# Graph attention on one core: Q's chunks start right behind those of keys and values

**Profile.** One profiled execution on the slowest core, in us unless ns is written; L12 is line 12 of the kernel. 1 busy time (PEld: TensorE's weight loads), 2 busy tenths in 40 slices (PEclk: granted clock), 3 DMA queues, 4 the chain that ended last, 5 costly groups with the idle time before them and its releaser, 6 DMA issues.

```text
span 2036.4 us, 45034 instructions
## 1 busy us (share of the span) xinstructions
PE 1535.0 (75%) x10440; PEld 1275.7 (63%) x10441; DVE 1487.5 (73%) x3833; ACT 1388.7 (68%) x3716; POOL 1521.9 (75%) x1617
## 2 busy tenths in 40 slices
PE   7688878878787777777777677778777778776785
PEld 6566666666665665666666566656665556665664
DVE  5577878878787777777677767767777776777676
ACT  5478777777786666666667667666666666666673
POOL 7777777777777777777777777777777777777774
PEclk9989999989999889888888989887888988889887
DMA  9668666666666666665656666565565655556552
GB/s 302 203 187 230 178 172 178 175 178 181 173 181 177 177 167 175 172 167 169 171 164 170 172 167 172 163 175 166 168 172 167 168 169 171 169 167 173 168 173 76
DMA packets 283970, 356.66 MB, mean 175 GB/s; under 512 B 145997, under 2 KB 180508, under 8 KB 283707
## 3 DMA queue, kind: packets, MB, share of 16 engines
q0 software_dynamic: 76288, 207.72, 35.4%
q1 hardware_dynamic: 206842, 145.79, 25.8%
q10 hardware_dynamic: 576, 0.26, 0.0%
HBM read 337.62 MB, written 15.97 MB: 174 GB/s over the span
## 4 chain that ended last, share of the span: by engine, by line
PE 26%; issue 20%; DVE 20%; POOL 13%; DMA 10%; DVEq 8%; SPq 2%; ACT 0%; POOLq 0%; ACTq 0%
PE psW L760 14%; POOL kv L608 13%; DMA kv<-kv_table,src_idx 9%; DVEq L306 6%; DVE msg L1160 6%; DVE acc L1183 5%; PE psE L739 5%; DVE prod L1143 3%; PE psT L723 3%; DVEq L1183 2%; PE psF L731 2%; DVE score L1148 1%; PE psE L683 1%; DMA attr<-in_edge_attr_dram 1%; PE psQ L749 1%
## 5 line engine op out<-in xcount | busy, mean ns | idle before, releaser
L608 POOL DMA_INDIRECT kv<-kv_table,src_idx x1568 | 1485.1, 947 | 480.9 <-issue 413.8
L760 PE MATMUL psW<-msg,hot 128*128 128x136 f32 x3224 | 544.3, 319 | 430.5 <-DVE msg L1160 426.9
L760 PEld LDWEIGHTS psW<-msg,hot 128*128 128x128 f32 x3224 | 467.0, 216 | 478.9 <-issue 457.0
L1134 DVE TENSOR_TENSOR prod<-kv,psE 128x512 f32<-128x512 f32 (+1 forms) x403 | 274.1, 680 | 360.0 <-issue 163.3
L899 ACT ACTIVATE hot<-iota,local 128x128 f32<-128x128 f32 x1612 | 508.7, 386 | 0.0
L739 PE MATMUL psE<-w_e,attrT 128*128 128x128 f32 x3224 | 503.9, 303 | 0.0
L739 PEld LDWEIGHTS psE<-w_e,attrT 128*128 128x128 f32 x3224 | 425.3, 206 | 107.2 <-issue 107.2
L921 ACT ACTIVATE psW<-clipped 128x32 f32<-128x32 f32 x403 | 81.0, 201 | 539.1 <-DVE clipped L1154 523.8
L1183 DVE TENSOR_TENSOR acc<-psW,acc 64x136 f32 x806 | 238.0, 295 | 106.8 <-PE psW L760 97.6
L723 PE MATMUL psT<-ident,attr 128*128 128x128 f32 x1612 | 283.4, 305 | 24.7 <-DMA attr<-in_edge_attr_dram 23.0
L904 ACT ACTIVATE hot<-hot,one 128x512 f32<-128x512 f32 x403 | 291.0, 722 | 13.1
(11 more groups left out here) (120 smaller groups left out, 550.2 us busy)
## 6 DMA issues: line engine op xcount, KB each, us to landing
attr<-in_edge_attr_dram SPq DMA_DIRECT2D x403, 256.0 KB
kv<-kv_table,src_idx POOLq DMA_INDIRECT x1568
early_xT<-kv_table SPq DMA_DIRECT2D x1536, 1.0 KB
q_near<-q_table SPq DMA_DIRECT2D x403, 32.0 KB
kv_table<-kv SPq DMA_DIRECT2D x12, 512.0 KB, 5.0
q_table<-q_stage SPq DMA_DIRECT2D x12, 384.0 KB, 3.3
hot<-in_x_dram SPq DMA_DIRECT2D x12, 256.0 KB, 5.1
xT<-in_x_dram SPq DMA_DIRECT2D x8, 384.0 KB
```

What stands on the lines that cost most here:

```text
L608: nc.gpsimd.indirect_dma_start(out=kv[:, g % RINGS, t, :], out_offset=None, in_=kv_table, in_offset=bass.IndirectOffsetOnAxis(ap=src_idx[: ...
L760: last = nc.tensor.matmul(psW[:, g % 2, 0:MW], hot[:, g % HOTS, t, :], msg[:, g % MSGS, t, :], start=(t == 0), stop=(t == TILES - 1))
L1134: last = nc.vector.tensor_tensor(tiles[:, 0:n, :], kv[:, u, 0:n, 0:dim], edges[:, 0:n, :], ALU.mult)
```

**Old kernel.**

| what | value |
|---|---|
| time, median of 3 (lowest to highest) | 2038.0 us (2037.06 to 2039.45) |
| profiled execution: its own time, its span | 2038.18 us, 2036.4 us |
| busy: PE, DVE, POOL, ACT | 1535.0, 1487.5, 1521.9, 1388.7 us |
| POOL's gathers of kv_table (L608) | 1568, 947 ns each; idle before them 480.9 us, of it "issue" 413.8 us |
| sums of messages (L760, PE) | 3224 matmuls, 544.3 us busy, 430.5 us idle before them |
| mean DMA rate | 175 GB/s |
| granted TensorE clock, mean | 0.889 of full speed |

**Reference program.**

```python
Qh, Kh, Vh = h @ WQ, h @ WK, h @ WV          # 6250 x 128 each, as (N, 8, 16)
Eh = edge_attr @ WE                          # 206250 x 128, as (E, 8, 16)
score = einsum('ehd,ehd,ehd->eh', Kh[src], Qh[dst], Eh) * 0.25
score = exp(clip(score, -5, 5))
wV = segment_sum(Vh[src] * score[:, :, None], dst)
Z  = segment_sum(score, dst)
out = layernorm(x + (wV / (Z[:, :, None] + 1e-6)).reshape(N, 128))
```

**Change tried.** Q's first chunk waits only for the last chunk of keys and values. The turn of `place_cols` moves behind Q's chunk 2, and the four turns of `local_rows` move behind Q's chunks 5, 8, 10 and 11, one in each, through the two PSUM banks that the projections of the early groups use. The last early projection moves from chunk 10 to chunk 12. The one store of the feature rows becomes four, behind Q's stores of chunks 3 to 6, and the first four loads of `attr` move from chunk 10 of keys and values to Q's chunks 8 to 11. SyncE waits until `kv_table` is stored before it stores Q. Group 15's gather waits for the four stores and for the fourth turn.

```diff
-PROJECT_AT = (0, 1, 3, 4, 6, 7, 9, 10)
+PROJECT_AT = (0, 1, 3, 4, 6, 7, 9, 12)
+COLUMNS_AT = 2
+LOCAL_AT = (5, 8, 10, 11)
+FEATURES_AT = (3, 4, 5, 6)
+ATTRS_AT = 8
+FEATS_AT = 11
...
+    def copied_turns(n):
+        return n + 1 - (n >= CH + COLUMNS_AT)
+    def turn_of(c):
+        return c if c < CH else CH + PROJECT_AT[c - CH]
...
-                elif c == CH - 3:
-                    for g in range(ATTRS):
-                        load_attr(g)
-            sp.wait_ge(feat_lo, 1)
-            sp.dma_start(near_table.rearrange("(c p) f e -> p c f e", p=P), feat_rows).then_inc(near_stored, 16)
+            for i in range(KV_STAGES):
+                sp.wait_ge(kv_stored[i], 16 * len(range(i, CH, KV_STAGES)))
             for c in range(CH):
-                if c == 3:
+                if c == 4:
                     sp.wait_ge(places_ok, 1)
...
-                elif c == 8:
-                    sp.wait_ge(near_stored, 16)
+                elif c == FEATS_AT:
+                    sp.wait_ge(near_stored, 16 * GC)
                     for k in range(2):
                         load_feats(k)
...
+                if c in FEATURES_AT:
+                    i = FEATURES_AT.index(c)
+                    if i == 0:
+                        sp.wait_ge(feat_lo, 1)
+                    sp.dma_start(near_table[i * P:(i + 1) * P, :, :], feat_rows[:, i, :, :]).then_inc(near_stored, 16)
+                if ATTRS_AT <= c < ATTRS_AT + ATTRS:
+                    load_attr(c - ATTRS_AT)
...
                 if g == RINGS - SPARE:
-                    pool.wait_ge(near_stored, 16)
-                    pool.wait_ge(unturned, 1)
+                    pool.wait_ge(near_stored, 16 * GC)
+                    pool.wait_ge(local_tr, TILES)
...
+            def free_turn(n):
+                if n - 2 == CH + COLUMNS_AT:
+                    pe.wait_ge(places_ok, 1)
+                elif n >= 2:
+                    pe.wait_ge(xT_ok, copied_turns(n - 2))
+            def turn_local(t, n):
+                if t == 0:
+                    pe.wait_ge(prep, 9)
+                free_turn(n)
+                for c in range(GC):
+                    last = nc.tensor.transpose(psX[n % 2][:, c * P:(c + 1) * P],
+                                               local_rows[:, c, t * P:(t + 1) * P], ident[:, :])
+                last.then_inc(local_tr, 1)
...
             kv_products(CH - 1)
-            turn_local()
-            pe.wait_ge(unturned, 1)
-            turn_columns()
+            pe.wait_ge(feat_lo, 1)
             pe.wait_ge(w_in, 32)
             for c in range(CH):
                 q_products(c)
-                if c in PROJECT_AT:
+                if c == COLUMNS_AT:
+                    turn_columns(CH + c)
+                elif c in LOCAL_AT:
+                    turn_local(LOCAL_AT.index(c), CH + c)
+                else:
                     early = CH + PROJECT_AT.index(c)
                     turn_nodes(early)
...
+            def copy_local(t, n):
+                act.wait_ge(local_tr, t + 1)
+                nc.scalar.activation(local[:, t, :], psX[n % 2][:, 0:G], ACT.Copy).then_inc(xT_ok, 1)
...
-            copy_turned()
             first_part(0)
             for c in range(CH):
-                if c in PROJECT_AT:
+                if c in LOCAL_AT:
+                    copy_local(LOCAL_AT.index(c), CH + c)
+                elif c in PROJECT_AT:
                     early = CH + PROJECT_AT.index(c)
                     copy_x(early)
...
-            dve.wait_ge(turned, 2)
-            nc.vector.tensor_copy(place_rows[:, :], psQ[0:3, 0, 0:G]).then_inc(places_ok, 1)
-            dve.wait_ge(places_ok, 1)
+            dve.wait_ge(feat_lo, 1)
             after_first(0)
             for c in range(CH):
...
+                if c == COLUMNS_AT:
+                    dve.wait_ge(columns_tr, 1)
+                    nc.vector.tensor_copy(place_rows[:, :], psX[(CH + c) % 2][0:3, 0:G]).then_inc(places_ok, 1)
```

More of the change, by code:

```diff
@@ L231, in graph_attention_layernorm @@
         near_stored = sem("near_stored")
-        turned = sem("turned")
-        unturned = sem("unturned")
+        columns_tr = sem("columns_tr")
+        local_tr = sem("local_tr")
         places_ok = sem("places_ok")
@@ L637, in _, with turn_columns @@
             pe.wait_ge(const_ready, 1)
[L639 to L649, removed]
+            def free_turn(n):
[11 more added lines that the diff above has]
+                last.then_inc(local_tr, 1)
+            def turn_columns(n):
                 pe.wait_ge(prep, 12)
+                free_turn(n)
                 for c in range(GC):
-                    last = nc.tensor.matmul(psQ[0:3, 0, c * P:(c + 1) * P], place_cols[:, c, :], ident[:, :],
+                    last = nc.tensor.matmul(psX[n % 2][0:3, c * P:(c + 1) * P], place_cols[:, c, :], ident[:, :],
                                             start=True, stop=True)
-                last.then_inc(turned, 1)
+                last.then_inc(columns_tr, 1)
             def turn_nodes(c):
@@ L661, in turn_nodes @@
                     pe.wait_ge(kv_in[c - CH], TILES * 16)
-                if c >= 2:
-                    pe.wait_ge(xT_ok, c - 1)
+                n = turn_of(c)
+                free_turn(n)
                 for i in range(chunk_windows(c) if c < CH else TILES):
@@ L668, in turn_nodes @@
                         nodes = x_last if c == CH - 1 else kv[:, c - CH, i, dim:2 * dim]
-                    last = nc.tensor.transpose(psX[c % 2][:, i * P:(i + 1) * P], nodes, ident[:, :])
+                    last = nc.tensor.transpose(psX[n % 2][:, i * P:(i + 1) * P], nodes, ident[:, :])
                 last.then_inc(x_tr, 1)
             def kv_products(c):
-                pe.wait_ge(xT_ok, c + 1)
+                pe.wait_ge(xT_ok, copied_turns(turn_of(c)))
                 if c == 0:
@@ L825, in copy_x @@
                         act.wait_ge(kv_mm, products_of(c - 1))
[L826 to L832, removed]
+                nc.scalar.activation(to, psX[turn_of(c) % 2][:, 0:n], ACT.Copy).then_inc(xT_ok, 1)
+            def copy_local(t, n):
+                act.wait_ge(local_tr, t + 1)
+                nc.scalar.activation(local[:, t, :], psX[n % 2][:, 0:G], ACT.Copy).then_inc(xT_ok, 1)
             def copy_kv(c):
@@ L935, in _ @@
             act.wait_ge(bias_ok, 3)
-            act.wait_ge(unturned, 1)
+            act.wait_ge(xT_ok, copied_turns(2 * CH - 1))
             act.wait_ge(w_in, 32)
```

**Estimate beforehand.** POOL's gathers were taken to pace the kernel almost from end to end. About 2.0 us off their start, partly given back at group 15, left about 1 us of gain: 2037.2 us, range 2033.5 to 2042.0.

**Outcome.** About level: a run takes 0.15% less time than it did.

The changed kernel took 2034.85 us (median of 22 runs, 2032.76 to 2037.75), the kernel before, run beside it, 2038.33 us (22 runs, 2035.46 to 2041.44). The ratio is 0.9985 with a 95% interval of 0.9979 to 0.9991, that is 3.1 us less (1.8 to 4.3). The profiled execution took 2035.28 us with a span of 2033.5 us.

What follows compares the result with a forecast made beforehand.

Steps and rivals of the forecast that it cites:

- POOL paces the kernel at 1.25 us for each gather: Main loop: one gather every 1.25 us without a hole, 1568 taking 1960 us; engines behind POOL have time to spare.
- The gathers begin 2.0 us earlier, as attr and the feature store leave the queues: First gather of kv_table: it idled 2.30 us against a normal pause of 0.3, so about 2.0 us come off.
- Group 15 gives the gain back, since the fourth turn comes at 84 to 85 us: Group 15's gathers wait for the fourth turn behind Q's chunk 11; in full this returns 2 us, about 1 us kept.
- Nothing else holds POOL: Main loop: it should start two or three us earlier, so no other wait delays POOL's gathers.
- The strongest way to the other side: feature pieces and attr crowd Q's stores: Q's stores: chunk 11 6 us later, group 15 holding gathers until about 91 us, 2043 us; slower by over 0.2% 0.17.

**Why the prediction was right.**

The prediction was 2037.2 us, within 0.2% of before. The time fell by 0.15%, to 2034.85 us: inside the range, with a gain of 3.1 us where about 1 us was forecast. That it fell inside the range is in part luck. The gathers' start gave 0.7 us less than was reckoned, group 15 took nothing back where 1 us had been set aside, and a wait for the loop that the change removed was not in the sum.

The main cause: the gathers start earlier (48.45 instead of 49.75 us) and the loop, which starts at 100.38 instead of 103.22 us, no longer holds them at group 20, where they had waited 0.76 us beyond the usual pause. Of the 2.35 us by which group 20's first gather comes earlier (108.57 instead of 110.92 us) these two make 2.06. Behind it stands a race: up to about 600 us two chains run side by side, POOL's gathers at one every 1.25 us and the main loop, which the gathers may lead only by a limited number of groups, and the later of them sets when the last gather starts; the end follows 23.2 to 23.9 us later in all eight traces. That the later chain decides was shown by holding them up: 8.0 us of extra work for POOL alone cost 6.1 us, 11.7 us for VectorE in the loop alone cost 8.8 us, and both together cost 8.8 us, not the sum. That the change needs the move of the turns is shown: with the transfers moved alone the ratio was 1.0002 (0.9993 to 1.0011), against 0.9985 (0.9979 to 0.9991) with both. That it needs the move of the transfers too is likely, but not shown by the time: with the turns moved alone it was 0.9995 (0.9986 to 1.0004), which overlaps.

Point by point:

- *POOL paces the kernel at 1.25 us for each gather.* Held: 1568 gathers, 0.946 us each with 0.30 us between. But the prediction went on that the other engines have time to spare, so that Q's earlier start was worth nothing by itself and only POOL's start counted. That step failed. Until 590 us VectorE never waited for a gather, so the loop ran at its own pace, 11.7 us put into it cost 8.8 us, and the kernel before itself lost 0.76 us waiting for it.
- *The gathers begin 2.0 us earlier, as attr and the feature store leave the queues.* The direction was right, the size was 1.30 us: 0.84 us of idle time stayed where 0.30 was assumed. The table's last store went out at 40.39 instead of 41.62 us, as SyncE no longer spent 3.13 us on issuing attr in front of it, and the gathers began 8.1 us behind it in both kernels; so in this pair an earlier issue came off, not a faster landing. With attr's loads put back in front of the last stores of the table, the gathers began at 50.68 us, so attr is enough to account for it; the part of the feature store was not run by itself. One run fits less well: with the transfers moved alone the gathers began at 49.53 us, only 0.2 us earlier than before.
- *Group 15 gives the gain back, since the fourth turn comes at 84 to 85 us.* This term was mis-sized. The turn was done by about 81.2 us, and the gathers came to group 15 at 83.47 us without a wait. The sum charged the turns' own time in full and had chunk 11 at 84 us, 4.7 earlier than before; it came at 79.7, 9.0 earlier, so that the turns ahead of it delayed Q by little, if at all. The wait itself is real: with the turns moved alone chunk 11 came at 86.14 us, the fourth turn ended at 87.64, and the gathers lost 0.97 us there.
- *Nothing else holds POOL.* In the kernel before, group 20 had waited 1.06 us for the loop, 0.76 us more than the usual pause; the row was at hand and was not put into the sum. In the changed kernel that wait is gone.
- *The strongest way to the other side: feature pieces and attr crowd Q's stores.* It happened, at another place: Q's last store left 6.3 us earlier but took 9.49 us to land instead of 6.59, and of 6.3 us the loop kept 2.8. With attr's loads put back alone, the near rows could be loaded 7.0 us behind that store instead of 9.7. In the changed kernel it did not reach the fourth turn. With the transfers moved alone, where Q gains nothing, the loop began 2.6 us later than before and the gathers lost 3.6 us at group 20.

The rest stays open. Near 596 and 632 us the gathers of the changed kernel waited 1.54 us for the loop, and those of the kernel before did not. This was not the loop's start but its pace. TensorE's timeline has the products of edges of group 0 and group 115, first before:

```profile
98.65 1.77 PE L739 MATMUL psE<-w_e,attrT 128*128 128x128 f32 x8
...
594.44 1.16 PE L739 MATMUL psE<-w_e,attrT 128*128 128x128 f32 x8
```

and in the changed kernel:

```profile
96.43 1.91 PE L766 MATMUL psE<-w_e,attrT 128*128 128x128 f32 x8
...
597.63 1.16 PE L766 MATMUL psE<-w_e,attrT 128*128 128x128 f32 x8
```

The loop of the changed kernel began 2.2 us earlier and was 3.2 us later at group 115. Over the six traces without extra work in the loop this stretch took 495.8 to 504.2 us, a spread wider than what the change moved, and no run shows why. Against the 1.54 us, the gathers' own time fell by 1.6 us in all (1485.1 to 1483.5), so that the last gather is earlier by the same 2.35 us as group 20's; in the six kernels of the experiments it was 1483.4 to 1484.2 us, also where the time did not fall. Single traces cannot tell whether either belongs to the change.

The Trainium skill, "Perfetto Trace Analysis", section "Identifying the Most-Contended Engine", takes the occupancy percentage as a fair measure of how near POOL is to its limit. This trace differs: from 200 to 300 us POOL was busy for 75.6 us of 100 with no gather late, as some 0.30 us lie between any two; whether that pause can be shortened no run here shows. The same page, section "Optimization Strategy", says that a kernel can have several regimes with different most-contended engines. The changed kernel's trace agrees: from 200 to 590 us VectorE was the busiest (310.5 of 390 us, PE 309.6, POOL 294.9), and from 800 to 1200 us POOL was (302.4 of 400 us, PE 294.5, VectorE 287.5); the loop waits for no gather in the first stretch and 40 times in the second.

**What to carry to other kernels.**

Where a producer's lead over its consumer is bounded, ask for each stretch which of the two is behind, not which is slower over the whole run: here the loop, though faster, could hold the gathers in the first 600 us, because it started 52 us after them (100.4 against 48.5 us). Test it by holding each side up, then both: a cost that is that of the longer hold and not the sum points to two chains of which the later decides. When a change has two halves, run each alone before crediting one of them.

**What the runs showed that was not expected.**

- Where loads are issued matters as much as when their data are needed: four attr loads took SyncE 2.5 to 3.1 us to issue. With them in front of the last stores of `kv_table` the gathers that wait for the table began at 49.75, 50.68 and 52.44 us in three kernels; without them, in the three others without work ahead of the gathers, at 48.45, 48.90 and 49.53 us.
- The granted TensorE clock, 0.889 to 0.896 of full speed on average in the eight traces, does not order their times: the kernel with held gathers had 0.896 and the changed kernel 0.893.
